# Row maxima by small reductions on scaled minima, and the maxima, the queries' stacking and the tail's turns moved by a unit

## The chip, the cores and the metric

The kernel runs as one program on the eight cores of one Trainium2 chip. Each core has its own engines: TensorE for matmuls (its rows are named PE, its weight loads PEld), VectorE (DVE), ScalarE (ACT), GpSimd (POOL) and SyncE (SP), which here only issues DMAs. The cores don't exchange data. The time of a run is that of the slowest core, in microseconds (us) of device time.

## The reference, cut to what matters

```python
def attn(query, key, value, in_proj, out_proj):           # (8, 1024, 512), 16 heads of 32
    q, k, v = split(query @ in_proj.T)                    # key and value inputs are not used
    scores = (q / sqrt(32)) @ k.T                         # causal mask
    return softmax(scores) @ v @ out_proj.T

x = x + attn(layernorm(x), ...)
x = x + ffn(layernorm(x), ...)    # 8 steps of a gated cell c = f*c + i*g, then tanh(x @ wo.T + c @ uo.T + bo)
```

In the second half the token axis plays the batch of the cell and the batch axis (8) its time.

## The kernel before, in words

**Tiling.** Each core owns 128 of the 1024 query tokens of every one of the 8 batches (b) and computes keys and values for all 1024. Heads are handled in groups of four, so there are 4 groups (g) a batch and 32 groups (n = 4b + g) in all. A group has 8 units (u), one for each 128 keys. All float32 operands of matmuls are split into a high and a low float16 part, so that a product takes three matmuls.

**One group.** While group n's scores, exponentials and products with the values run unit by unit, TensorE also computes, between them, the keys of group n+2, a quarter of the next batch's values, the row maxima of group n+1, and, in fixed units, one stage of the previous batch's tail (output projection, second layer norm).

**Order of work.** It is written out by hand: `timeline()` makes one list of steps, and each engine runs those of its steps in the order of that list. An engine that waits for a semaphore holds up everything behind it in its own list. `MAX_AT`, `TAIL`, `KEYS_AT` and `VALUES_AT` say in which unit a step is put.

**The row maxima** (`max_chunk`, six matmuls per group, called c0 to c5 here). c0 and c1 cover the late half of the keys for two pairs of heads (line 868, `ks` and `qs` as operands), c2 to c5 the early half, one head each (line 874). They go to two PSUM banks in turn (`MAXB + count % 2`), so each waits until DVE has read the one two before it (`max_read`). c0 also waits for `k_stacked` and `q_stacked`. DVE reads each with a `tensor_tensor_reduce` (lines 1469 and 1472) that adds the mask and takes the maximum. Ahead of c2's read it copies the two columns of `mx_late` into `mx_from`, with two `tensor_copy` of 64 x 2 float32 (lines 1466 and 1467), since c2 to c5 start from those values. In unit 6 `max_parts` scales the four maxima by -1/32768 and splits them into two float16 parts (lines 1482 and 1483), and late in unit 7 `max_rows` (line 884) turns them by a matmul, which ACT copies into `qs` (line 1079) before group n+1's first scores.

**Keys.** `keys(n+2, half, part)`: half 0 is made in unit 0, half 1 in units 1 and 2. ACT copies the high part (line 1060) and DVE subtracts for the low part (`keys_low`, line 1442) in units 1 and 3, each into `kstage`. After the second half SP issues 12 DMAs (line 641) that stack `kstage` into `ks`. Group n+2's c0 comes one group later, and ACT may overwrite `kstage` only when these 12 have landed.

**Queries.** In unit 7 of g 0 the next batch's queries are made; in unit 0 of g 1 (`queries_low`) DVE makes their low part and SP issues 12 DMAs (line 650) that stack them into `qs`. They are needed first by c0 in g 3. SP's list holds these, the 12 key stacks of every group, and the loads and stores of all else, in one order.

**Work banks.** Three PSUM banks are handed out in turn, in the order in which steps finish (`work_uses`): key halves, values, queries, the heads' turn, the projection, the second norm's turn. `take(use)` makes PE wait until the use three before it has been read. For the keys that is `k_done`, the end of `keys_low`. `values_in(b+1, t, 0)` takes its bank in units 3 and 5 and finishes in 4 and 6.

**The tail** of batch b-1: `heads_turn` (line 778) and `project_out` (line 767, 12 matmuls) in units 1 and 2 of g 1, `add_own` (DVE line 1513) in unit 6, `ln2_stats` in unit 7, then in g 2 `ln2_apply`, `ln2_high`, `ln2_low` (line 1498) and `ln2_turn` (line 778) in units 0 to 2.

Of the kernel before, what the change touches and what calls it, by code (L numbers as in the profile page):

```python
# [66 lines left out]
MAX_AT = {1: (0,), 2: (1, 2), 3: (3,), 4: (4,), 5: (5,)}  # L67
# [6 lines left out]
TAIL = {"heads_norm": (0, 6), "heads_high": (0, 7), "heads_low": (1, 0), "heads_turn": (1, 1), "project_out": (1, 2),  # L74
        "add_own": (1, 6), "ln2_stats": (1, 7), "ln2_apply": (2, 0), "ln2_high": (2, 0), "ln2_low": (2, 1),
        "ln2_turn": (2, 2)}
# [51 lines left out]
def timeline():  # L128
# [3 lines left out]
    def add(*step):  # L132
        steps.append(step)
# [48 lines left out]
    add("queries_low", 0)  # L182
    add("weight_turn", 3)
# [35 lines left out]
    for n in range(GROUPS):  # L219
        b, g = divmod(n, NG)  # L220
        for u in range(UNITS):
# [35 lines left out]
            if (g, u) == (1, 0) and b + 1 < B:  # L257
                add("queries_low", b + 1)
            for stage, at in TAIL.items():
                if b and (g, u) == at:  # L260
                    add(stage, b - 1)
# [85 lines left out]
def build(nc, a):  # L347
    with ExitStack() as ctx:
# [200 lines left out]
        def _(sp):  # L549
# [94 lines left out]
            def queries_low(b):  # L644
# [3 lines left out]
                for r, l in enumerate((0, 1, 0)):  # L648
                    for h in range(HG):
# [72 lines left out]
            def output(b):  # L722
# [6 lines left out]
                 "queries_low": queries_low, "masks": masks, "piece_top": piece_top, "piece_low": piece_low,  # L729
# [449 lines left out]
        def _(pool):  # L1179
            def constants():  # L1180
# [5 lines left out]
                nc.gpsimd.memset(mx_from[:, :], MASKED).then_inc(made, 1)  # L1186
# [121 lines left out]
        def _(dve):  # L1308
# [142 lines left out]
            def max_chunk(n, k):  # L1451
# [9 lines left out]
                if k == HG // 2:  # L1461

                    dve.wait_ge(max_read, count)
                    late = mx_late[LATE:P, :], mx_late[0:LATE, :]
                    by_pair = mx_from[LATE:P, :].rearrange("p (k s) -> p s k", s=2)
                    nc.vector.tensor_copy(by_pair[:, 0], late[0])
                    after(nc.vector.tensor_copy(by_pair[:, 1], late[1]))
                if k < HG // 2:
                    nc.vector.tensor_tensor_reduce(unmaxed[:, count % 2], ps[:, MAXB + count % 2, :], mask_q[:, HALF:T], 1.0,  # L1469
                                                   MASKED, ALU.add, ALU.max, mx_late[:, k:k + 1]).then_inc(max_read, 1)  # L1470
                else:
                    nc.vector.tensor_tensor_reduce(unmaxed[:, count % 2], ps[:, MAXB + count % 2, :], mask_q[:, 0:HALF], 1.0,  # L1472
                                                   mx_from[:, h:h + 1], ALU.add, ALU.max, mxall[:, h:h + 1]
                                                   ).then_inc(max_read, 1)

            def max_parts(n):
# [5 lines left out]
                after(nc.vector.tensor_scalar(by_head[:, 0], mxall[:, :], -1.0 / SHIFT_ROW, None, ALU.mult))  # L1482
# [192 lines left out]
```

## Time and profile before

| | |
|---|---|
| times of the runs | 881.45, 881.75, 883.68 us; median 881.75 us |
| the profiled execution | 882.0 us, of which core 1, the slowest, spans 880.2 us |
| spans of the cores | 868.3 to 880.2 us |
| busy share on core 1 | PE 85%, DVE 65%, ACT 53%, POOL 43% |
| mean granted TensorE clock | 0.958 to 0.968 on the cores |
| chain that ended last | PE 39%, SP's queue 17%, DVE 15%, DMA 11% |

Times count from the first instruction of the core. The scores of group 0 begin at 95 us, group 31 ends at about 728 us, and the cell's steps fill the rest, with PE busy without a gap from 749 to 861 us. In the middle a group takes about 20 us. A row of the timeline gives start, duration, engine, line and operation; a bracket gives the idle time of that engine just before it, and who ended it.

### The profile page before, as it was taken

Reading aid. Unit: us, or ns where it says so; the run is one execution under the profiler, and the core shown is the slowest. Engines: PE = TensorE matmul, PEld = TensorE weight load, DVE = VectorE, ACT = ScalarE, POOL = GpSimd, SP = SyncE. Lnnn points to the kernel's source line nnn. Section 1 sums busy time; section 2 is a strip of 40 time slices with the busy share of each in tenths; the row PEclk is TensorE's granted clock in tenths of the full one; section 3 lists DMA queues with packets and bytes.
Section 4 is the critical chain, followed back from the end, with each engine's and each line's share of the span. In section 5 each row is a group of like instructions: output and inputs, shape, how many; then the busy total and the mean of one; then the engine's idle time right before and its main releaser. Section 6 shows DMA issues by size and latency. Waiting matters only on the chain.

```text
span 880.2 us, 21001 instructions; the slowest of 8 cores (868.3 to 880.2 us)
## 1 busy us (share of the span) xinstructions
PE 747.3 (85%) x8242; PEld 476.0 (54%) x8242; DVE 572.4 (65%) x1220; ACT 462.1 (53%) x940; POOL 381.0 (43%) x374
## 2 busy tenths in 40 slices
PE   1576779798889999989898898899978998999992
PEld 0242345454446455544554454446544568999991
DVE  5785956984875888598668768665534525344347
ACT  3323546554655666666566766666746553233223
POOL 5425526754754575375446545752323330000002
PEclk9989899999999999999998999999999999999997
DMA  8636164555466465655664555534835600300002
GB/s 261 193 71 188 43 190 129 175 150 168 132 179 201 119 191 151 200 143 172 176 182 130 171 151 157 168 94 123 282 98 168 212 29 14 122 2 2 2 3 96
DMA packets 74658, 119.71 MB, mean 136 GB/s; under 512 B 26176, under 2 KB 37440, under 8 KB 72512
## 3 DMA queue, kind: packets, MB, share of 16 engines
q1 hardware_dynamic: 74560, 118.37, 45.7%
q8 instruction: 66, 1.08, 0.5%
q14 instruction: 32, 0.26, 0.1%
HBM read 75.28 MB, written 14.74 MB: 102 GB/s over the span
## 4 chain that ended last, share of the span: by engine, by line
PE 39%; SPq 17%; DVE 15%; DMA 11%; issue 8%; POOL 6%; ACT 3%; DVEq 0%; ACTq 0%; POOLq 0%
PE ps L767 31%; SPq L641 13%; DMA ks<-kstage 3%; POOL pt L1283 2%; PE ps L919 2%; DVE xt L1423 2%; DMA xt<-in_x_t 2%; SPq L650 2%; PE ps L901 2%; DMA piece<-in_w_ff 1%; POOL xn L1276 1%; DMA moments<-moments_dram 1%; PE ps L868 1%; POOL xt L1266 1%; PE ps L874 1%
## 5 line engine op out<-in xcount | busy, mean ns | idle before, releaser
L1283 POOL TENSOR_TENSOR pt<-p,pt 128x512 f16<-128x512 f32 (+7 forms) x256 | 204.4, 804 | 283.9 <-ACT p L1096 283.3
L767 PE MATMUL ps<-xn,w_in 128*128 128x512 f16 (+1 forms) x1152 | 219.9, 338 | 2.0 <-DVE xn L1363 1.8
L767 PE MATMUL ps<-w_in,xn 128*128 128x512 f16 x768 | 189.5, 386 | 0.9 <-DVE xn L1432 0.7
L1093 ACT ACTIVATE pt<-ps,exp_scale 128x512 f16<-128x512 f32 (+7 forms) x256 | 127.8, 499 | 93.6 <-PE ps L903 93.5
L767 PEld LDWEIGHTS ps<-xn,w_in 128*128 128x128 f16 x1152 | 90.4, 101 | 86.0 <-issue 24.3
L1096 ACT ACTIVATE p<-ps,exp_scale 128x512 f32<-128x512 f32 (+7 forms) x256 | 128.4, 502 | 2.8 <-POOL pt L1283 2.8
L919 PEld LDWEIGHTS ps<-v,pt 128*128 128x128 f16 x2048 | 95.6, 98 | 47.6 <-issue 4.0
L1472 DVE CUSTOM_DVE_ANT_0 unmaxed<-ps,mask_q,mx_from 128x512 bf16<-128x512 f32 x128 | 93.6, 748 | 40.8 <-PE ps L874 39.2
L767 PEld LDWEIGHTS ps<-w_in,xn 128*128 128x128 f16 x768 | 73.6, 99 | 79.0 <-issue 5.8
L919 PE MATMUL ps<-v,pt 128*128 128x65 f16 x2048 | 105.7, 194 | 0.7 <-POOL pt L1283 0.3
L1469 DVE CUSTOM_DVE_ANT_0 unmaxed<-ps,mask_q 128x512 bf16<-128x512 f32 x64 | 43.7, 685 | 70.1 <-PE ps L868 70.1
L901 PE MATMUL ps<-qs,ks 128*128 128x128 f16 (+7 forms) x1024 | 78.9, 197 | 9.2 <-ACT qs L1079 7.7
L1153 ACT ACTIVATE xs<-ps,gate_bias,gate_scale 128x128 f32<-128x128 f32 x96 | 37.0, 454 | 80.9 <-PE ps L767 80.9
L1073 ACT ACTIVATE v<-ps 128x512 f16<-128x512 f32 x64 | 39.2, 612 | 62.8 <-PE ps L767 62.8
L767 PE MATMUL ps<-kstage,w_in 128*128 128x128 f16 x1152 | 69.2, 221 | 0.0
L874 PE MATMUL ps<-ks,qs 96*128 96x512 f16 x128 | 49.8, 392 | 22.5 <-DVE mx_late L1469 12.5
L767 PE MATMUL ps<-v,xn 128*128 128x128 f16 x1152 | 68.4, 219 | 0.0
L767 PEld LDWEIGHTS ps<-kstage,w_in 128*128 128x128 f16 x1152 | 66.4, 99 | 0.2
L901 PEld LDWEIGHTS ps<-qs,ks 128*128 128x128 f16 x1024 | 52.7, 98 | 24.8 <-ACT qs L1079 20.2
L767 PEld LDWEIGHTS ps<-v,xn 128*128 128x128 f16 x1152 | 65.4, 98 | 0.2
L1266 POOL TENSOR_TENSOR xt<-xt,moments 128x1024 f32<-128x1024 f32 x25 | 59.8, 2392 | 10.0 <-DMA moments<-moments_dram 5.5
L1298 POOL TENSOR_TENSOR pt<-pt,xt 128x512 f32<-128x512 f32 x4 | 6.0, 1502 | 129.3 <-ACT xt L1169 129.3
(138 smaller groups left out, 1013.9 us busy)
## 6 DMA issues: line engine op xcount, KB each, us to landing
ks<-kstage SPq DMA_DIRECT2D x384, 64.0 KB, 2.0
piece<-in_w_ff SPq DMA_DIRECT2D x64, 256.0 KB, 4.2
xt<-in_x_t SPq DMA_DIRECT2D x26, 512.0 KB, 4.9
xs<-in_x_nat SPq DMA_DIRECT2D x24, 512.0 KB, 6.3
ff_dram<-piece_parts SPq DMA_DIRECT2D x32, 256.0 KB, 3.3
moments<-moments_dram SPq DMA_DIRECT2D x7, 1024.0 KB, 7.7
pt<-in_x_nat SPq DMA_DIRECT2D x8, 512.0 KB, 8.8
xn<-ff_dram SPq DMA_DIRECT2D x4, 1024.0 KB, 10.1
```

What stands on the lines that cost most here:

```text
L641: sp.dma_start(ks_v[r * D:(r + 1) * D, n % K_SLOTS, h], kstage_v[h * D:(h + 1) * D, l]).then_inc(k_stacked, 16)
L767: last = nc.tensor.matmul(out, lhs(x, e), rhs(y, e), start=start and e == 0 and k == 0, stop=stop and e == EC - 1 and k == len(PASSES) - 1 ...
L874: nc.tensor.matmul(ps[:, MAXB + count % 2, :], qs[0:3 * D, b % 2, g, h, :], ks_v[0:3 * D, n % K_SLOTS, h, 0:HALF], start=True, stop=True). ...
L901: nc.tensor.matmul(bank[:, h, 0:NQ - u * OWN], ks_v[:, n % K_SLOTS, h, u * P:(u + 1) * P], qs[:, b % 2, g, h, u * OWN:NQ], start=h == 0, s ...
L919: last = nc.tensor.matmul(bank[:, h], pt_v[:, u, l, h, :], v_v[:, b % 2, u, g * HG + h, :], start=(u, h, l) == (0, 0, 0), stop=(u, h, l) = ...
L1073: nc.scalar.activation(v_v[:, b % 2, t, :, 0:D], work(use).rearrange("p (h d) -> p h d", h=H), ACT.Copy).then_inc(v_high, 1)
L1093: nc.scalar.activation(pt_v[:, u, 0, :, u * OWN:NQ], bank, ACT.Exp, scale=exp_scale[:, 0:1])
L1096: nc.scalar.activation(p32[:, count % 2, :, 0:columns], bank, ACT.Exp, scale=exp_scale[:, 0:1]).then_inc(exp_done, 1)
L1266: nc.gpsimd.tensor_tensor(chunk_at(b, e), chunk_at(b, e), moments_v[:, 0], ALU.subtract).then_inc(centered, 1)
L1283: nc.gpsimd.tensor_tensor(pt_v[:, u, 1, :, u * OWN:NQ], p32[:, count % 2, :, 0:NQ - u * OWN], pt_v[:, u, 0, :, u * OWN:NQ], ALU.subtract). ...
L1469: nc.vector.tensor_tensor_reduce(unmaxed[:, count % 2], ps[:, MAXB + count % 2, :], mask_q[:, HALF:T], 1.0, MASKED, ALU.add, ALU.max, mx_l ...
L1472: nc.vector.tensor_tensor_reduce(unmaxed[:, count % 2], ps[:, MAXB + count % 2, :], mask_q[:, 0:HALF], 1.0, mx_from[:, h:h + 1], ALU.add, ...
```

## The change

- `max_chunk` computes minima of the scaled, negated scores: the scale -1/32768 goes into the `tensor_tensor_reduce`, with `min` for `max`, and `mx_from` and the start value change sign accordingly.
- The two `tensor_copy` ahead of c2's read become two `tensor_reduce` over one element each.
- In `max_parts` the `tensor_scalar` becomes a `tensor_reduce` over one element (it rounds to float16), the `scalar_tensor_tensor` a `tensor_tensor`.
- `MAX_AT`: c0 moves from unit 1 to unit 2, ahead of the keys' matmuls there, c1 behind them; c2 goes from unit 2 to 3, c3 from 3 to 4; c4 goes from 4 to 5, where it comes ahead of the values' matmuls, and c5 stays in unit 5, now behind them.
- The queries' 12 stacking DMAs are issued in two parts of 6, in unit 0 of g 1 and unit 0 of g 2.
- The tail: `heads_turn` to (1, 2), `project_out` to (1, 3), `add_own` to (1, 5), `ln2_stats` to (1, 6), `ln2_apply` to (1, 7), `ln2_turn` to (2, 3), as (g, u).

```diff
-MAX_AT = {1: (0,), 2: (1, 2), 3: (3,), 4: (4,), 5: (5,)}
+MAX_AT = {2: (0, 1), 3: (2,), 4: (3,), 5: (4, 5)}
...
-TAIL = {"heads_norm": (0, 6), "heads_high": (0, 7), "heads_low": (1, 0), "heads_turn": (1, 1), "project_out": (1, 2),
-        "add_own": (1, 6), "ln2_stats": (1, 7), "ln2_apply": (2, 0), "ln2_high": (2, 0), "ln2_low": (2, 1),
-        "ln2_turn": (2, 2)}
+TAIL = {"heads_norm": (0, 6), "heads_high": (0, 7), "heads_low": (1, 0), "heads_turn": (1, 2), "project_out": (1, 3),
+        "add_own": (1, 5), "ln2_stats": (1, 6), "ln2_apply": (1, 7), "ln2_high": (2, 0), "ln2_low": (2, 1),
+        "ln2_turn": (2, 3)}
+STACK_QUERIES_AT = ((1, 0), (2, 0))
...
+            if (g, u) in STACK_QUERIES_AT and b + 1 < B:
+                add("queries_stack", b + 1, STACK_QUERIES_AT.index((g, u)))
...
-            def queries_low(b):
+            def queries_stack(b, part):
...
-                    for h in range(HG):
+                    for h in range(part * HG // 2, (part + 1) * HG // 2):
...
-                nc.gpsimd.memset(mx_from[:, :], MASKED).then_inc(made, 1)
+                nc.gpsimd.memset(mx_from[:, :], -MASKED).then_inc(made, 1)
...
-                    late = mx_late[LATE:P, :], mx_late[0:LATE, :]
+                    late = mx_late[LATE:P, :].unsqueeze(2), mx_late[0:LATE, :].unsqueeze(2)
                     by_pair = mx_from[LATE:P, :].rearrange("p (k s) -> p s k", s=2)
-                    nc.vector.tensor_copy(by_pair[:, 0], late[0])
-                    after(nc.vector.tensor_copy(by_pair[:, 1], late[1]))
+                    nc.vector.tensor_reduce(by_pair[:, 0], late[0], AX_X, ALU.max)
+                    after(nc.vector.tensor_reduce(by_pair[:, 1], late[1], AX_X, ALU.max))
                 if k < HG // 2:
-                    nc.vector.tensor_tensor_reduce(unmaxed[:, count % 2], ps[:, MAXB + count % 2, :], mask_q[:, HALF:T], 1.0,
-                                                   MASKED, ALU.add, ALU.max, mx_late[:, k:k + 1]).then_inc(max_read, 1)
+                    nc.vector.tensor_tensor_reduce(unmaxed[:, count % 2], ps[:, MAXB + count % 2, :], mask_q[:, HALF:T],
+                                                   -1.0 / SHIFT_ROW, -MASKED, ALU.add, ALU.min, mx_late[:, k:k + 1]
+                                                   ).then_inc(max_read, 1)
                 else:
-                                                   mx_from[:, h:h + 1], ALU.add, ALU.max, mxall[:, h:h + 1]
-                                                   ).then_inc(max_read, 1)
+                                                   -1.0 / SHIFT_ROW, mx_from[:, h:h + 1], ALU.add, ALU.min,
+                                                   mxall[:, h:h + 1]).then_inc(max_read, 1)
...
-                after(nc.vector.tensor_scalar(by_head[:, 0], mxall[:, :], -1.0 / SHIFT_ROW, None, ALU.mult))
-                nc.vector.scalar_tensor_tensor(by_head[:, 1], mxall[:, :], -1.0 / SHIFT_ROW, by_head[:, 0], ALU.mult,
-                                               ALU.subtract).then_inc(max_split, 1)
+                after(nc.vector.tensor_reduce(by_head[:, 0], mxall[:, :].unsqueeze(2), AX_X, ALU.max))
+                nc.vector.tensor_tensor(by_head[:, 1], mxall[:, :], by_head[:, 0], ALU.subtract).then_inc(max_split, 1)
```

## Rows read from the trace of the kernel before

**Rows 1.** Stretches of core 1: length, busy time (instructions) of each engine, clock, DMA.

```profile
114.00:720.00 606.00, 539.57 (x5406) 305.24 (x5403) 414.25 (x863) 369.76 (x761) 318.13 (x318) 0.97 0.55 161
459.40:481.90 22.50, 19.78 (x169) 10.19 (x169) 19.40 (x33) 14.29 (x28) 15.90 (x14) 0.85 0.46 133
```

**Rows 2.** PE's waits from 114 to 720 us: line, releaser, total, times, longest.

```profile
PE ps L868 <- DMA ks<-kstage: 26.1, 15, 4.9
PE ps L874 <- DVE mx_late L1469: 11.4, 9, 2.8
PE ps L874 <- DVE mxall L1472: 9.7, 12, 1.4
PE ps L884 <- DVE mparts L1483: 4.8, 3, 2.1
PE ps L778 <- DVE parts L1498: 3.4, 4, 1.3
```

**Rows 3.** Timeline, SP's queue and PE's c0, around groups 13 to 15.

```profile
361.19 9.04 SPq L650 DMA_DIRECT2D qs<-qstage  x12
371.59 7.36 SPq L641 DMA_DIRECT2D ks<-kstage  x12
...
391.65 8.24 SPq L641 DMA_DIRECT2D ks<-kstage  x12
...
401.40 0.41 PE L868 MATMUL ps<-ks,qs 96*64 96x512 f16 x2 [1.21 <-DMA ks<-kstage]
```

**Rows 4.** Timeline of group 14 (g 2): PE and DVE at the row maxima.

```profile
380.44 0.41 PE L868 MATMUL ps<-ks,qs 96*64 96x512 f16 x2 [1.02 <-DMA ks<-kstage]
...
383.35 0.68 DVE L1469 CUSTOM_DVE_ANT_0 unmaxed<-ps,mask_q 128x512 bf16<-128x512 f32 x1
...
387.42 1.27 DVE L1466 COPY mx_from<-mx_late 64x2 f32<-64x2 f32 x1
388.71 0.85 DVE L1467 COPY mx_from<-mx_late 64x2 f32<-64x2 f32 x1
...
390.41 0.39 PE L874 MATMUL ps<-ks,qs 96*128 96x512 f16 x1 [0.98 <-DVE mxall L1472]
```

**Rows 5.** Small and reducing DVE operations by line: count, ns min/median/max.

```profile
L1466 DVE COPY mx_from<-mx_late x32: 165/641/2002, 70.8 to 695.7; 64x2 f32<-64x2 f32 x32
...
L1482 DVE TENSOR_SCALAR mparts<-mxall x32: 159/172/2308, 87.8 to 704.8; 128x4 f16<-128x4 f32 x32
...
L1531 DVE TENSOR_REDUCE piece_tops<-piece x32: 652/673/689, 101.7 to 325.5; 128x1 f32<-128x512 f32 x32
```

**Rows 6.** Timeline at the first `max_parts`, before group 0.

```profile
86.73 3.32 POOL L1266 TENSOR_TENSOR v<-v,moments 128x1024 f32<-128x1024 f32 x1
...
87.77 2.31 DVE L1482 TENSOR_SCALAR mparts<-mxall 128x4 f16<-128x4 f32 x1
90.11 2.04 DVE L1483 SCALAR_TENSOR_TENSOR mparts<-mxall,mparts 128x4 f16<-128x4 f32 x1
...
92.30 0.27 PE L884 MATMUL ps<-ident,mparts 128*32 128x128 f16 x1 [10.90 <-DVE mparts L1483]
```

**Rows 7.** Timeline of group 13 (g 1), unit 3: PE, and DVE's answer.

```profile
367.74 0.38 PE L874 MATMUL ps<-ks,qs 96*128 96x512 f16 x1
367.96 1.46 PE L767 MATMUL ps<-w_in,xn 128*128 128x512 f16 x6
...
368.16 0.75 DVE L1472 CUSTOM_DVE_ANT_0 unmaxed<-ps,mask_q,mx_from 128x512 bf16<-128x512 f32 x1 [1.62 <-PE ps L874]
...
368.83 0.69 DVE L1442 TENSOR_TENSOR kstage<-ps,kstage 128x512 f16<-128x512 f32 x1
```

**Rows 8.** Timeline of group 13, from c5 to `max_rows`.

```profile
371.55 0.38 PE L874 MATMUL ps<-ks,qs 96*128 96x512 f16 x1
...
373.80 0.46 DVE L1483 SCALAR_TENSOR_TENSOR mparts<-mxall,mparts 128x4 f16<-128x4 f32 x1
...
375.45 0.23 PE L884 MATMUL ps<-ident,mparts 128*32 128x128 f16 x1
```

More of the change, by code:

```diff
@@ L182, in timeline @@
     add("queries_low", 0)
+    add("queries_stack", 0, 0)
+    add("queries_stack", 0, 1)
     add("weight_turn", 3)
@@ L728, in _ @@
                  "moments_in": moments_in, "load_chunk": load_chunk, "keys_low": keys_low,
-                 "queries_low": queries_low, "masks": masks, "piece_top": piece_top, "piece_low": piece_low,
+                 "queries_stack": queries_stack, "masks": masks, "piece_top": piece_top, "piece_low": piece_low,
                  "heads_norm": heads_norm, "add_own": add_own,
@@ L1463, in max_chunk @@
                     dve.wait_ge(max_read, count)
-                    late = mx_late[LATE:P, :], mx_late[0:LATE, :]
+                    late = mx_late[LATE:P, :].unsqueeze(2), mx_late[0:LATE, :].unsqueeze(2)
                     by_pair = mx_from[LATE:P, :].rearrange("p (k s) -> p s k", s=2)
-                    nc.vector.tensor_copy(by_pair[:, 0], late[0])
-                    after(nc.vector.tensor_copy(by_pair[:, 1], late[1]))
+                    nc.vector.tensor_reduce(by_pair[:, 0], late[0], AX_X, ALU.max)
+                    after(nc.vector.tensor_reduce(by_pair[:, 1], late[1], AX_X, ALU.max))
                 if k < HG // 2:
-                    nc.vector.tensor_tensor_reduce(unmaxed[:, count % 2], ps[:, MAXB + count % 2, :], mask_q[:, HALF:T], 1.0,
-                                                   MASKED, ALU.add, ALU.max, mx_late[:, k:k + 1]).then_inc(max_read, 1)
-                else:
-                    nc.vector.tensor_tensor_reduce(unmaxed[:, count % 2], ps[:, MAXB + count % 2, :], mask_q[:, 0:HALF], 1.0,
-                                                   mx_from[:, h:h + 1], ALU.add, ALU.max, mxall[:, h:h + 1]
-                                                   ).then_inc(max_read, 1)
+                    nc.vector.tensor_tensor_reduce(unmaxed[:, count % 2], ps[:, MAXB + count % 2, :], mask_q[:, HALF:T],
+                                                   -1.0 / SHIFT_ROW, -MASKED, ALU.add, ALU.min, mx_late[:, k:k + 1]
+                                                   ).then_inc(max_read, 1)
+                else:
+                    nc.vector.tensor_tensor_reduce(unmaxed[:, count % 2], ps[:, MAXB + count % 2, :], mask_q[:, 0:HALF],
+                                                   -1.0 / SHIFT_ROW, mx_from[:, h:h + 1], ALU.add, ALU.min,
+                                                   mxall[:, h:h + 1]).then_inc(max_read, 1)
             def max_parts(n):
```

## The prediction

> **What bounds the kernel now.** I read the stretches first. From 114 to 720 us PE is busy 539.6 of 606 us, DVE 414, ACT 370 and POOL 318 [rows 1]. PE is the engine that is nearly full, and every other step hangs on it, so what can be won there is its idle time, 606 - 539.6 = 66.4 us. The waits of PE say where that lies [rows 2]: 26.1 us ahead of c0, for the stacked keys; 11.4 + 9.7 us ahead of c1 to c5, for DVE to read a bank; 4.8 us ahead of `max_rows`; 3.4 us ahead of a turn. These five make 55.4 us. Nothing of the change touches the projections or the cell's steps after 728 us, where the order stays as it is.
>
> Then I read the timeline of single groups, to see why each wait is there. In group 14 kl (the second `keys_low`) ended at about 391.6 us, SP's 12 stacks ran from 391.65 to 399.9, and the next group's c0, in unit 1, waited 1.21 us until 401.40 [rows 3]. In group 13 the queries' 12 DMAs held SP from 361.2 to 370.2, and the stacks began only at 371.59 and ended at 378.95; the c0 after them waited 1.02 us [rows 3, 4]. So c0's wait is a chain: kl, 8 us of issue on SP, some 2 us of landing.
>
> The DVE's rows show small copies of 64 x 2 elements that take 1.27 and 0.85 us, with c4's matmul waiting 0.98 us behind them [rows 4]. The same copy takes 0.165 us at best and 0.64 us at the median [rows 5]. They last until a POOL operation ends: at the start POOL works from 86.73 to 90.05 us, and a `tensor_scalar` of four elements begun at 87.77 ends at 90.08 [rows 6]. Reductions don't show this: 32 of them on 512 elements lie between 0.652 and 0.689 us, all taken while POOL works as much as elsewhere [rows 5].
>
> The Trainium skill states the same in SBUF — State Buffer, section "Who interferes with whom": copies and `tensor_scalar` can enter a mode that takes the port pair that GpSimd uses, `tensor_reduce` never does on this chip, and an operation with two SBUF inputs contends as well. By that rule the trace agrees, and it speaks against one piece of the change: the new `tensor_tensor` in `max_parts` still has two SBUF inputs. Another rule, in VectorE: DVE Perf Modes, section "Rules for kernel authors", calls `tensor_reduce` the slowest DVE operation on a hot path; the price by it would be one element a cycle, which is nothing on one or two elements, so the sum is the same by either.
>
> **The change, part by part.** All sums are made against the profiled execution, 882.0 us, 0.25 us over the median of 881.75; I carry them over unchanged.
>
> (a) *c0 a unit later, kl sooner, queries in two parts.* c0 goes from 2.1 us into its group to about 4.1 (a unit without maxima is 1.3 us of keys and 0.5 of the rest). In unit 3 kl came behind the reads of c2 and c3; now only c2's is ahead of it and the copies are short, which is 0.75 us of a read [rows 7] and up to 1.8 us of copies sooner (1.27 + 0.85 against two of 0.165) [rows 4, 5]. In g 1 SP is held by 6 instead of 12 DMAs, half of 9.04 us [rows 3]. So slack of about 2 us plus 1 to 2 us is set against 15 waits of 1.7 us on average; only the longest, 4.9 us, where SP was held by a store of the weights' pieces, should leave something. I take 26.1 to 4: **-22 us**, bounds -26 and -16.
>
> What hides behind it: ACT may overwrite `kstage` only when the stacks have landed, at the start of the next group. That wait stays on ACT, and PE can run to unit 3 before it needs ACT's exponentials of unit 1, so it costs PE nothing as long as the stacks land within some 5 us of the group's start. The second 6 query DMAs, in g 2, go out while SP is free until kl, and their first user is in g 3; the loads behind them have about a group of slack. Cost zero.
>
> (b) *The small steps.* The waits of line 874 for `mxall` are c4 waiting for c2's read behind the copies [rows 4]. With c4 in unit 5 and c2 in unit 3, and reads that start at once, I take 9.7 to 2: **-7.7 us** (-9.7 to -4).
>
> (c) *The turn of the second norm a unit later* removes its wait for `parts` [rows 2]: **-3.4 us** (-3.4 to 0). `heads_turn` a unit later had nothing to gain.
>
> (d) *The start.* PE waits 10.9 us for the first `max_parts`, in which a `tensor_scalar` of 2.31 and then a step of 2.04 us each sit out a POOL operation [rows 6]. The reduction ends at about 87.95, the second step then still waits for POOL's end at 90.05: about 90.1 instead of 92.15. **-2.0 us** (-2.3 to 0).
>
> (e) *c2 behind c0.* c2 must wait for c0's read. In group 14 that read began 2.9 us after its matmul [rows 4], since DVE had a backlog of norm, scaling and pieces from the group's start. With c0 at 4.1 and c2 at 6.2 us, and c0's read not before 7 to 8.5 us into such a group, I expect c2 to wait 1 to 2 us in five or six groups of g 2, and as before in groups 1 and 5, where DVE waits for a transfer (the 2.8 us of [rows 2]). 11.4 becomes 13.5: **+2 us** (-4 to +14).
>
> (f) *c5 behind the values' matmuls.* c5 comes 1.46 us later against `max_rows`, and in g 1 `add_own` (0.7 us) now stands ahead of `max_parts`. In group 13 the distance was 3.9 us, of which 1.2 us was spare [rows 8]; now it is 2.5 us with 0.7 us more work in it, or about 0.5 us short, in each of seven g 1 groups, and the groups that had lost 4.8 us lose about as much as before. **+4 us** (-1 to +9). `ln2_stats` and `ln2_apply` come sooner, behind `max_parts`, in a g whose DVE has idle time; zero.
>
> (g) *A work bank.* Before, `heads_turn` was finished ahead of the second key half, so the values' matmuls of unit 3 in g 1 took the bank of the turn. Now the order of uses is key half 0, key half 1, turn, projection, values. The values take the bank of key half 1 and wait for `k_done`, that is for kl, which stands on DVE behind c2's read. In group 13 these matmuls came 0.22 us after the maxima's matmul of that unit began; DVE's read began 0.42 us after it, and kl ended 0.69 us after 368.83, or 1.78 us after it [rows 7]. Two short reductions add 0.38 us (twice 0.165 [rows 5] and the gaps). The wait is 1.78 + 0.38 - 0.22 = 1.95 us, with nothing on PE to cover it: `project_out`, the products with the values and the next scores are all behind it in PE's list. It falls in each g 1 with both a tail and next values, six groups (5, 9, ..., 25): **+11.7 us** (+10 to +14).
>
> Sum: -22 - 7.7 - 3.4 - 2 + 2 + 4 + 11.7 = -17.4 us, so 882.0 - 17.4 = **864.6 us**. PE would then still be idle some 50 us of the loop. The granted clock is 0.97 over the loop and 0.85 in the worst group [rows 1]: it falls to the lower level (1.2 GHz) for short times after stalls. Fewer stalls could give some of that back, the new ones in g 1 could take some. I take 0, bounds -5 and +4.
>
> **The rivals.**
> - *DVE keeps up (chance 0.2).* The new stall in g 1 gives DVE and ACT 2 us to catch up, reads of c0 aren't late, (e) is -4 and (f) 0, the clock gives 3 back: 882.0 - 22 - 7.7 - 3.4 - 2 - 4 + 11.7 - 3 = about 852 us. For it: DVE is busy only 414 of 606 us. Against it: in g 2 it is busy 19.4 of 22.5 us [rows 1].
> - *The stacks are late all the same (0.1).* PE arrives sooner, so each step of the chain kl, stack, landing is asked for sooner, and the landing lies behind larger transfers: half of c0's 26.1 us stays, as in the wait of 4.9 us. That is +9 on the forecast, about 874 us.
> - *The reads pile up ahead of c2 (0.1), the case on the other side.* c0 and c1 are now read in one unit, behind the first `keys_low` and whatever DVE has from the group's start, and c2 needs c0's read one unit on. If c2 waits in all groups and not in some, the gain is gone at (17.4 + 2) / 28 = 0.7 us a group more; at the 1 us that group 14 would show it is +28 - 2 = +26 us: 890 us. For it: the late read in group 14 [rows 4]. Against it: in group 13 DVE's reads began 0.42 us after the matmul, having waited 1.62 us for it [rows 7].
> - That the reductions don't escape POOL would cost (b) and (d), about 9 us, and (a) a little: 875 us. The rows of reductions speak against it, and I count it within the second rival's range.
>
> **How the numbers follow.** The forecast has 0.6, the rivals 0.2, 0.1 and 0.1. The bounds of the terms, taken as independent (half-widths 5, 3, 2, 1, 9, 5, 2 and 4.5 us), give about 13 us either way; cut to eight in ten that reaches from 852 to 877, and I set 850 to 877 to hold the first rival. A difference of under 0.3% (2.6 us) can't be told from no change in this kernel. Faster than 879.1 us are the forecast, the first two rivals and little else, 0.86; within 0.3% and slower share the third rival's 0.1 and the forecast's tail: 0.06 and 0.08.
>
> **What the profile after would show.** (a) PE's waits for the stacked keys at some 4 us, with the stacks in g 1 starting when kl ends. (b) Two reductions of about 0.16 us in every group, and PE's waits for `mxall` under 3 us. (d) `max_rows` at about 90.3 instead of 92.30 us. (e) PE's waits for `mx_late` around 13 us, mostly in g 2. (f) Waits of `max_rows` near 9 us, in g 1 about 0.5 us each, with the second step of `max_parts` still reaching 2 us at times. (g) Six waits of about 2 us of line 767 for DVE line 1442, in unit 3 of g 1; if they are not there, the forecast is 12 us too high. What would make it wrong above all is (e), the one term whose bounds lie far apart.

## The result, and the profile after

The changed kernel takes 878.69 us at the median against 883.26 us for the kernel before in the same session: a ratio of 0.9949, with a 95% interval of 0.9924 to 0.9974. It is faster by 0.5%, some 4.5 us, where 17 us were forecast, and the median lies just above the predicted range, which ended at 877 us.

The page of after, and its list of cores (span, mean granted TensorE clock):

```profile
span 881.5 us, 21007 instructions; the slowest of 8 cores (861.0 to 881.5 us)
...
PE 748.0 (85%) x8242; PEld 472.7 (54%) x8242; DVE 534.8 (61%) x1220; ACT 460.5 (52%) x940; POOL 380.2 (43%) x374
```

```profile
core 1: 866.5 us, clock 0.960
core 2: 881.5 us, clock 0.949
```

VectorE has lost 4 points of its share, and PE, the bound, is as busy as it was. The profiled execution of after took 883.2 us, 4.5 us more than its median, and its cores lie 20 us apart where those of before lay 12 apart. One core against one core would mislead here. In some executions the cores of a die are granted a lower clock and take longer: the ratios leave these out and the medians don't, and in the profiled executions of c5_early and bank_high cores 2 and 3 were granted only 0.93 to 0.94, so that their spans, busy times and clocks below are too unfavourable. So the sums below are means over the eight cores: the mean span went from 874.3 to 870.5 us, PE's busy time from 746.5 to 744.1, and its idle time from 127.8 only to 126.3 us.

Core 1 from 114 to 720 us, for [rows 1]: the stretch, and PE's waits (line, releaser; total, times, longest), for [rows 2].

```profile
114.00:720.00 606.00, 541.64 (x5573) 307.60 (x5571) 380.98 (x871) 372.20 (x771) 317.49 (x322) 0.97 0.55 160
```

```profile
PE ps L879 <- DVE mx_late L1474: 15.6, 7, 6.2
PE ps L889 <- DVE mparts L1489: 14.2, 11, 1.7
PE ps L772 <- DVE kstage L1447: 11.9, 7, 2.1
PE ps L906 <- ACT qs L1084: 8.2, 7, 2.1
PE ps L873 <- DMA ks<-kstage: 6.2, 1, 6.2
```

The same code stands five lines further down than in the kernel before (c0 and c1 in line 873, c2 to c5 in 879). The 26.1 us for the stacked keys are 6.2, in one wait. In their place stand 14.2 us ahead of `max_rows`, 11.9 us for `kstage` by line 772 (a work bank), and 15.6 us ahead of c2, in 7 waits of up to 6.2 us where 9 of up to 2.8 us had made 11.4. The gain went into new waits.

Three stretches show how. Group 13, unit 3, of core 1, for [rows 7]:

```profile
363.31 0.38 PE L879 MATMUL ps<-ks,qs 96*128 96x512 f16 x1
...
363.73 0.15 DVE L1471 TENSOR_REDUCE mx_from<-mx_late 64x2 f32<-64x2 f32 x1 [0.48 <-PE ps L879]
363.89 0.15 DVE L1472 TENSOR_REDUCE mx_from<-mx_late 64x2 f32<-64x2 f32 x1
364.08 0.75 DVE L1478 CUSTOM_DVE_ANT_0 unmaxed<-ps,mask_q,mx_from 128x512 bf16<-128x512 f32 x1
364.75 0.69 DVE L1447 TENSOR_TENSOR kstage<-ps,kstage 128x512 f16<-128x512 f32 x1
...
365.50 1.47 PE L772 MATMUL ps<-w_in,xn 128*128 128x512 f16 x6 [1.80 <-DVE kstage L1447]
```

The values' matmuls, which followed the maxima's matmul of their unit by 0.22 us in [rows 7], now wait 1.80 us until `keys_low` has read its bank. The two small steps take 0.15 us each.

The same group from c5 to `max_rows`, for [rows 8]:

```profile
373.19 0.38 PE L879 MATMUL ps<-ks,qs 96*128 96x512 f16 x1
...
374.89 0.74 DVE L1518 SCALAR_TENSOR_TENSOR x<-ps,y_scale,x_own 128x512 f32<-128x512 f32 x1
375.08 2.35 POOL L1271 TENSOR_TENSOR xt<-xt,moments 128x1024 f32<-128x1024 f32 x1
375.55 0.15 DVE L1488 TENSOR_REDUCE mparts<-mxall 128x4 f16<-128x4 f32 x1
375.74 1.72 DVE L1489 TENSOR_TENSOR mparts<-mxall,mparts 128x4 f16<-128x4 f32 x1
...
377.60 0.22 PE L889 MATMUL ps<-ident,mparts 128*32 128x128 f16 x1 [1.72 <-DVE mparts L1489]
```

The second step of `max_parts` begins 0.66 us after POOL's `center` (line 1271, a subtraction for a later batch's norm) and ends 0.03 us after it. `max_rows` came 3.9 us after c5 before, without a wait; it now comes 4.4 us after it, 1.72 of them a wait.

Group 9 on core 2, the slowest:

```profile
284.37 0.41 PE L873 MATMUL ps<-ks,qs 96*64 96x512 f16 x2
...
294.31 0.69 DVE L1536 TENSOR_REDUCE piece_tops<-piece 128x1 f32<-128x512 f32 x1 [10.31 <-DMA piece<-in_w_ff]
294.91 0.68 DVE L1474 CUSTOM_DVE_ANT_0 unmaxed<-ps,mask_q 128x512 bf16<-128x512 f32 x1
...
295.66 0.61 PE L879 MATMUL ps<-ks,qs 96*128 96x512 f16 x1 [8.17 <-DVE mx_late L1474]
```

c0 was in its bank at 284.8, but DVE stood idle for 10.31 us for a piece of the weights that comes ahead of c0's read in its list. c2 paid 8.17 us for it.

### The profile page after: what moved, and what is told of

Read it like the earlier page. It is cut to its first block, busy times and chain, and to the rows that moved or that the text cites. A ratio compares the mean times of both kernels' runs of the same rounds, so it can differ in the third digit from the quotient of the medians.

```text
span 881.5 us, 21007 instructions; the slowest of 8 cores (861.0 to 881.5 us)
## 1 busy us (share of the span) xinstructions
PE 748.0 (85%) x8242; PEld 472.7 (54%) x8242; DVE 534.8 (61%) x1220; ACT 460.5 (52%) x940; POOL 380.2 (43%) x374
## 4 chain that ended last, share of the span: by engine, by line
PE 47%; DVE 15%; SPq 12%; DMA 11%; issue 7%; POOL 5%; ACT 4%; DVEq 0%; ACTq 0%; POOLq 0%
PE ps L772 37%; SPq L646 9%; DMA piece<-in_w_ff 4%; PE ps L924 3%; PE ps L906 2%; PE ps L879 2%; DMA ks<-kstage 2%; POOL pt L1288 2%; DVE xt L1428 2%; DMA moments<-moments_dram 1%; DVE mparts L1489 1%; DVE kstage L1447 1%; POOL xn L1281 1%; DVE unmaxed L1474 1%; DMA moments_dram<-token_moments 1%
## 5 line engine op out<-in xcount | busy, mean ns | idle before, releaser
L1288 POOL TENSOR_TENSOR pt<-p,pt 128x512 f16<-128x512 f32 (+7 forms) x256 | 202.2, 798 | 285.9 <-ACT p L1101 285.5
L772 PE MATMUL ps<-xn,w_in 128*128 128x512 f16 (+1 forms) x1152 | 223.3, 342 | 2.0 <-DVE xn L1368 1.8
L1101 ACT ACTIVATE p<-ps,exp_scale 128x512 f32<-128x512 f32 (+7 forms) x256 | 129.2, 505 | 14.7 <-POOL pt L1288 14.6
L772 PEld LDWEIGHTS ps<-xn,w_in 128*128 128x128 f16 x1152 | 92.3, 102 | 79.6 <-issue 18.2
L924 PEld LDWEIGHTS ps<-v,pt 128*128 128x128 f16 x2048 | 93.2, 98 | 50.8 <-issue 6.3
L1447 DVE TENSOR_TENSOR kstage<-ps,kstage 128x512 f16<-128x512 f32 x64 | 43.9, 686 | 58.2 <-ACT kstage L1065 58.2
L879 PE MATMUL ps<-ks,qs 96*128 96x512 f16 x128 | 49.7, 391 | 27.7 <-DVE mx_late L1474 26.3
```

The source lines that it names most:

```text
L772: last = nc.tensor.matmul(out, lhs(x, e), rhs(y, e), start=start and e == 0 and k == 0, stop=stop and e == EC - 1 and k == len(PASSES) - 1 ...
L879: nc.tensor.matmul(ps[:, MAXB + count % 2, :], qs[0:3 * D, b % 2, g, h, :], ks_v[0:3 * D, n % K_SLOTS, h, 0:HALF], start=True, stop=True). ...
L924: last = nc.tensor.matmul(bank[:, h], pt_v[:, u, l, h, :], v_v[:, b % 2, u, g * HG + h, :], start=(u, h, l) == (0, 0, 0), stop=(u, h, l) = ...
L1101: nc.scalar.activation(p32[:, count % 2, :, 0:columns], bank, ACT.Exp, scale=exp_scale[:, 0:1]).then_inc(exp_done, 1)
L1288: nc.gpsimd.tensor_tensor(pt_v[:, u, 1, :, u * OWN:NQ], p32[:, count % 2, :, 0:NQ - u * OWN], pt_v[:, u, 0, :, u * OWN:NQ], ALU.subtract). ...
L1447: nc.vector.tensor_tensor(kstage_v[:, 1, cols], work(USE["keys", n, half]), kstage_v[:, 0, cols], ALU.subtract).then_inc(k_done, 1)
```

## The experiments

All numbers in this table but the ratios are of one profiled execution of each kernel, in us, as means over its eight cores; the waits are those of PE from 96 to 690 us. Ratios are to the kernel before, timed in the same session. Its median was 883.26 us in the session of after; 880.04 in that of bank_back to moves_only; 885.63 in that of bank_high to c5_early; and 881.90 in the last, from turn_back on, which ran on another chip than the two before. Where kernels of different sessions are compared, the ratios are the firmer ground.

| kernel | ratio (95%) | span | PE busy | PE idle | clock | stacked keys | `mx_late` | `max_rows` | bank |
|---|---|---|---|---|---|---|---|---|---|
| before | 1 | 874.3 | 746.5 | 127.8 | 0.963 | 26.3 | 11.3 | 5.4 | 0 |
| after | 0.9949 (0.9924 to 0.9974) | 870.5 | 744.1 | 126.3 | 0.958 | 6.9 | 19.8 | 14.7 | 11.7 |
| bank_back | 0.9692 (0.9653 to 0.9732) | 843.5 | 736.3 | 107.2 | 0.969 | 6.4 | 12.6 | 14.8 | 0 |
| high_only | 0.9882 (0.9850 to 0.9914) | 862.8 | 744.6 | 118.2 | 0.960 | 6.9 | 22.4 | 1.1 | 11.8 |
| steps_only | 0.9718 (0.9680 to 0.9755) | 848.5 | 742.3 | 106.3 | 0.965 | 19.1 | 10.7 | 1.1 | 0 |
| moves_only | 1.0161 (1.0122 to 1.0199) | 886.2 | 748.9 | 137.3 | 0.952 | 8.4 | 21.8 | 16.2 | 12.2 |
| bank_high | 0.9637 (0.9591 to 0.9684) | 841.1 | 743.6 | 97.5 | 0.961 | 7.3 | 16.6 | 1.1 | 0 |
| combined | 0.9591 (0.9534 to 0.9648) | 836.1 | 738.8 | 97.3 | 0.968 | 8.1 | 13.8 | 0.2 | 0 |
| steps_max_at | 0.9663 (0.9620 to 0.9705) | 843.2 | 739.8 | 103.4 | 0.969 | 5.7 | 8.8 | 6.4 | 0 |
| c5_early | 0.9658 (0.9608 to 0.9707) | 847.9 | 745.5 | 102.3 | 0.957 | 6.6 | 16.6 | 0.9 | 0 |
| turn_back | 0.9779 (0.9732 to 0.9826) | 852.3 | 741.7 | 110.6 | 0.963 | 6.4 | 17.6 | 14.6 | 0 |
| no_split | 0.9626 (0.9591 to 0.9662) | 839.7 | 737.1 | 102.5 | 0.970 | 3.4 | 10.1 | 13.8 | 0 |
| best | 0.9618 (0.9581 to 0.9654) | 838.1 | 736.7 | 101.4 | 0.970 | 7.8 | 12.5 | 0.7 | 0 |
| best_loads | 0.9576 (0.9531 to 0.9621) | 835.2 | 738.5 | 96.7 | 0.970 | 1.0 | 11.8 | 0.7 | 0 |

The column of `mx_late` holds the waits of c2 for DVE's read of c0, and those of c3 for the read of c1. On core 1 they are all c2's in after and bank_back, and 7 of 10 are c3's in before.

### bank_back: the turn and the projection one unit back

```diff
-TAIL = {..., "heads_turn": (1, 2), "project_out": (1, 3),
+TAIL = {..., "heads_turn": (1, 1), "project_out": (1, 2),
```

> The changed kernel with the turn of the heads and the projection back in units 1 and 2 of g 1, so that the values' matmuls of unit 3 take the turn's bank again and not that of the second key half. If the bank is what holds them, the six or seven waits of line 772 for DVE line 1447 (11.1 to 12.2 us a core) are gone and the time falls by 8 to 12 us against the changed kernel, to about 868. Rival: the values would wait anyway, for ACT or DVE that are late in that unit, or the stall comes back as a longer wait of c2 or of max_rows; then PE's idle time in the loop and the time stay within 3 us of the changed kernel.

Measured: ratio 0.9692, median 853.43 us. The bank's waits are gone, all 11.7 us, but the mean span fell by 27.0 us. PE's idle time fell by 19.1 and its busy time by 7.8 us at the same 8242 matmuls, with the clock up from 0.958 to 0.969. 7.2 us of the idle time came from c2's waits, which are for another bank. By the ratios, without these two entries of the order the change brings 3.1%, with them 0.5%. And more than the bank was in them.

### turn_back: only the turn back, the projection still a unit later

```diff
-TAIL = {..., "heads_turn": (1, 2), "project_out": (1, 3),
+TAIL = {..., "heads_turn": (1, 1), "project_out": (1, 3),
```

> The changed kernel with only the heads' turn back in unit 1 of g 1; the projection stays in unit 3. The values' matmuls then take the turn's bank, as in the kernel before, so their waits for the second key half (11.7 us a core) must be gone. With turn and projection both back the kernel won 26.6 us on the median. If the bank is all of it, this kernel reaches the same, near 0.969 of the kernel before. Rival: the 12 matmuls of the projection, which stood between c1 and c2, were also the cover for DVE's late reads in groups 1, 5, 9; without them PE's waits for mx_late stay near 20 us (12.6 with both back), and the ratio is 0.975 to 0.983.

Measured: ratio 0.9779; mean span 852.3 us, 18.2 under after and 8.8 over bank_back. The bank's waits are gone here too, but c2's remain at 17.6 us against 12.6. So the turn's place decides the bank, and the projection's place most of what c2 waits more: on the mean of the cores turn_back loses 3.2 us in group 5 and 4.3 in group 9 where bank_back loses 1.2 and 0.6, and in the other groups it loses no more than bank_back. In turn_back, core 1, group 5:

```profile
197.83 0.41 PE L873 MATMUL ps<-ks,qs 96*64 96x512 f16 x2
...
203.00 0.61 PE L879 MATMUL ps<-ks,qs 96*128 96x512 f16 x1 [4.24 <-DVE mx_late L1474]
...
205.96 3.58 PE L772 MATMUL ps<-w_o,turned 128*128 128x512 f16 x12
```

And in bank_back, the same group:

```profile
195.35 0.41 PE L873 MATMUL ps<-ks,qs 96*64 96x512 f16 x2
195.69 2.76 PE L772 MATMUL ps<-w_o,turned 128*128 128x512 f16 x12
...
198.71 0.38 PE L879 MATMUL ps<-ks,qs 96*128 96x512 f16 x1
```

The 12 matmuls of the projection stood between c1 and c2 and gave DVE 2.8 us to get to c0's read. One unit later they stand behind c2, and the wait is bare. Not all of the 4.24 us is the missing cover: the transfer that DVE stood idle for ended 3.83 us after c1 began here and 0.94 us after it in bank_back, and the 12 matmuls hide 2.8 us at most. The same 12 took 3.58 us behind it: the clock granted from 203 to 210 us was 0.67, which is partly the lower level of 1.2 GHz, against 1.00 from 194 to 201 us in bank_back, where PE had no pause. That is where part of the busy time goes.

### high_only: `max_parts` without its second step

```diff
-                after(nc.vector.tensor_reduce(by_head[:, 0], mxall[:, :].unsqueeze(2), AX_X, ALU.max))
-                nc.vector.tensor_tensor(by_head[:, 1], mxall[:, :], by_head[:, 0], ALU.subtract).then_inc(max_split, 1)
+                nc.vector.tensor_reduce(by_head[:, 0], mxall[:, :].unsqueeze(2), AX_X, ALU.max).then_inc(max_split, 1)
```

> The changed kernel without the second step of max_parts: the low part of the row shifts is left out (the shift is then rounded to float16, the same for all keys of a row). If the waits of max_rows (13 to 17 us a core, 1.7 us in each g 1) come from that step's wait for POOL, they fall below 4 us, and the time by 7 to 12 us, to about 869. Rival: c5 is simply too near to max_rows, whatever the step costs; then half of the waits or more stay, at some 1 us each, and the time falls by less than 4 us.

Measured: ratio 0.9882, against 0.9949 for after. `max_rows`' waits fell from 14.7 to 1.1 us, the mean span by 7.7. Of the 13.6 us that these waits gave up, c2's took back 2.6 and ACT's copy of the rows into `qs` 4.5 (6.1 to 10.6 us), as PE reaches the next group's first scores sooner. The step is the cause of the waits, and about 60% of it can be won.

### steps_only and moves_only: the two halves of the change

steps_only is the schedule of before (`MAX_AT`, `TAIL`, all 12 query DMAs at once) with the new arithmetic. moves_only is after with the old kinds of operation in it:

```diff
-                    nc.vector.tensor_reduce(by_pair[:, 0], late[0], AX_X, ALU.max)
-                    after(nc.vector.tensor_reduce(by_pair[:, 1], late[1], AX_X, ALU.max))
+                    nc.vector.tensor_copy(by_pair[:, 0].unsqueeze(2), late[0])
+                    after(nc.vector.tensor_copy(by_pair[:, 1].unsqueeze(2), late[1]))
...
-                after(nc.vector.tensor_reduce(by_head[:, 0], mxall[:, :].unsqueeze(2), AX_X, ALU.max))
+                after(nc.vector.tensor_scalar(by_head[:, 0], mxall[:, :], 1.0, None, ALU.mult))
```

> The kernel before with the small steps alone (reductions and scaled minima), nothing moved. By the forecast's terms (b) and (d) and a part of (a): PE's waits of line 874 for mxall fall from about 10 us to 3, the start comes 2 us sooner, the second key half is ready up to 1.8 us sooner: 6 to 12 us faster than the kernel before. Rival: the short steps only hand the time to the next wait, that for the stacked keys, which grows; then the time is within 2 us of the kernel before.

> The changed kernel with copies and a tensor_scalar in place of the three small reductions (scaled minima kept), so all moves and none of the small steps. If the moves cost what the traces show (bank 12 us, max_rows 10, c2 5 to 13) and win the waits for stacked keys (20 us), it is within 6 us of the kernel before, and some 5 to 12 us slower than the changed kernel. Rival: with the moves made the small steps no longer matter, since c4 comes two units behind c2; then it equals the changed kernel within 2 us.

Measured: 0.9718 and 1.0161. The small steps alone are worth 2.8%, 26 us of the mean span; the moves alone cost 1.6%. The two don't quite add up: 0.9718 x 1.0161 is 0.9875 and the whole is 0.9949. PE's waits on core 1 from 96 to 690 us, first in steps_only, then in moves_only:

```profile
PE ps L874 <- DMA ks<-kstage: 18.0, 13, 3.1
PE ps L907 <- ACT qs L1085: 10.7, 9, 2.4
PE ps L880 <- DVE mx_late L1475: 7.5, 6, 2.7
```

```profile
PE ps L879 <- DVE mx_late L1474: 26.8, 11, 8.0
PE ps L889 <- DVE mparts L1489: 17.2, 13, 1.9
PE ps L772 <- DVE kstage L1447: 12.4, 7, 2.6
```

(In steps_only the code stands one line further down than in after: c0 and c1 are in line 874.) steps_only has no `mxall` waits in this list (9.8 us before), 7 us less for the stacked keys and 4 us less ahead of `max_rows`. moves_only wins the keys (26.3 to 8.4) and pays for them in three places. The steps were taken for 7.7 + 2.0 us and for a part of (a), and they carry the whole gain. steps_only has the scaled minima with them; moves_only keeps the minima too, so there the kinds of operation alone make the difference to after, 2.1%.

### steps_max_at: the maxima's move with the steps, and nothing else

```diff
-MAX_AT = {1: (0,), 2: (1, 2), 3: (3,), 4: (4,), 5: (5,)}
+MAX_AT = {2: (0, 1), 3: (2,), 4: (3,), 5: (4, 5)}
```

(against steps_only)

> The small steps and the new places of c0 to c5, with the tail and the queries' stacking as in the kernel before. If these places win the waits for stacked keys (19 us on the kernel with the small steps alone) and lose some 14 us at max_rows, it is within 5 us of that kernel, 852 to 857, and close to the changed kernel with the bank put back. Rival: without the split of the queries the stacks of g 1 stay late, the waits for stacked keys stay above 12 us, and it is slower than the small steps alone, above 860.

Measured: 0.9663 against 0.9718 for steps_only. The waits for the stacked keys fall from 19.1 to 5.7 us, and c2's to 8.8, the least of all runs: with the tail where it was, c2's later place costs nothing. `max_rows` goes from 1.1 to 6.4 us, less than half of what was expected. Only 5 us of the mean span is left of a wait that is 13.4 us shorter, and the intervals of the two ratios overlap.

### c5_early: c5 back ahead of the values' matmuls

```diff
-MAX_AT = {2: (0, 1), 3: (2,), 4: (3,), 5: (4, 5)}
+MAX_AT = {2: (0, 1), 3: (2,), 4: (3, 4), 5: (5,)}
```

(against bank_back)

> The changed kernel with the bank put back and c4 in unit 4, behind the values' matmuls, so that c5 comes ahead of them in unit 5 as before. The low part stays. If max_rows waits since c5 comes 1.5 us later, its waits fall from 15 to about 5 us and the time to 846 to 849. Rival: the wait is only for POOL's 2.35 us operations, which the second step meets wherever it is; then the waits stay above 10 us and the time at 853.

Measured: 0.9658; `max_rows`' waits fall from 14.8 to 0.9 us with no operation left out. Timeline of group 13:

```profile
359.31 2.35 POOL L1271 TENSOR_TENSOR xt<-xt,moments 128x1024 f32<-128x1024 f32 x1
...
362.11 0.15 DVE L1488 TENSOR_REDUCE mparts<-mxall 128x4 f16<-128x4 f32 x1
362.29 0.17 DVE L1489 TENSOR_TENSOR mparts<-mxall,mparts 128x4 f16<-128x4 f32 x1
...
362.86 2.35 POOL L1271 TENSOR_TENSOR xt<-xt,moments 128x1024 f32<-128x1024 f32 x1
...
363.59 0.23 PE L889 MATMUL ps<-ident,mparts 128*32 128x128 f16 x1
```

The step falls between two of POOL's operations and takes 0.17 us instead of 1.72. So the waits of `max_rows` need c5 close by and POOL's operation. They need a third thing, which steps_max_at shows: c5 stands as late there as in after, but `add_own` is still in unit 6, behind the steps. Core 1, group 13 of steps_max_at (`max_parts` is in lines 1489 and 1490 there):

```profile
354.54 0.15 DVE L1489 TENSOR_REDUCE mparts<-mxall 128x4 f16<-128x4 f32 x1
354.72 0.17 DVE L1490 TENSOR_TENSOR mparts<-mxall,mparts 128x4 f16<-128x4 f32 x1
354.73 2.39 POOL L1272 TENSOR_TENSOR xt<-xt,moments 128x1024 f32<-128x1024 f32 x1
354.90 0.75 DVE L1519 SCALAR_TENSOR_TENSOR x<-ps,y_scale,x_own 128x512 f32<-128x512 f32 x1
```

The second step is just ahead of `center`, and `add_own` (line 1519) comes behind it. In after the 0.74 us of `add_own` come first, and the step begins 0.66 us into `center`. no_split below, which differs from steps_max_at only in the places of `add_own`, `ln2_stats`, `ln2_apply` and `ln2_turn`, has 13.8 us of these waits against 6.4. Most of c5_early's gain didn't come through: c2's waits rose by 4.0 us and those for ACT's copy by 3.6, and the ratio is only 0.0034 under bank_back's, with overlapping intervals.

### bank_high and combined: both causes out together

bank_high joins bank_back and high_only; combined also puts the pieces' maxima a unit later:

```diff
-TOPS_AT, TOPS_SKIP, SPLITS_AT, SCALE_LATER = (1, 6, 7), ((1, 1), (2, 1)), (0, 6), 4
+TOPS_AT, TOPS_SKIP, SPLITS_AT, SCALE_LATER = (2, 6, 7), ((1, 2), (2, 2)), (0, 6), 4
```

> The changed kernel with the heads' turn and the projection back in units 1 and 2 of g 1, and without the second step of max_parts (the low part of the row shifts is left out). Alone these two gave 26.6 and 9.2 us on the median. If they are two separate stalls on PE, together they give some 34 us or more: about 845. Rival: both are the same slack used twice, and the second gives less than 3 us on top of the first: 850 to 854.

> As the last, with the weight pieces' first reduction of unit 1 moved to unit 2, behind the reads of c0 and c1 (the low part of the row shifts is left out here too). In the changed kernel DVE waits 4 to 10 us in groups 5 and 9 for a piece's transfer ahead of c0's read, and PE's c2 waits for that (12 to 20 us a core in the loop). If c0's place behind that wait is the cause, PE's waits for mx_late fall by half and the time by 4 to 8 us more, to about 840. Rival: the transfer is simply late and whatever PE needs next from DVE waits as long; then no change against the kernel without the move.

Measured: 0.9637 and 0.9591. After bank_back (0.9692) each brings about 0.5%, with intervals that overlap their neighbours'. c2's waits are 16.6 and 13.8 us: the pieces' place takes some of it away, not most. On core 1 of combined the longest, 4.52 us, is in group 1, after DVE had stood idle 5.98 us for another transfer (`xs`, for the norms); the pieces' own waits of 2.31 and 4.46 us cost c2 nothing there.

### no_split: all 12 query DMAs in unit 0 of g 1

```diff
-STACK_QUERIES_AT = ((1, 0), (2, 0))
+STACK_QUERIES_AT = ((1, 0), (1, 0))
```

(against bank_back, both parts issued there)

> The changed kernel with turn and projection back, and all 12 of the queries' stacking DMAs in unit 0 of g 1 as in the kernel before. If the split is what lets the stacks of g 1 start when the keys are ready, PE's waits for stacked keys rise from 6.4 to about 12 us a core and the ratio from 0.969 to 0.975. Rival: with c0 a unit later there is slack enough, and nothing changes within 0.003.

Measured: 0.9626, and the waits for the stacked keys fell from 6.4 to 3.4 us where they should have risen. The split brings nothing, and by the means it costs some 4 us of span; the intervals of 0.9626 and 0.9692 overlap a little. The traces show where the 3 us of waits are: in one, in group 27, which takes 5.2 to 7.5 us on the cores of bank_back and 1.2 to 4.1 us in no_split. The keys that it waits for are stacked in group 26. SP's queue on core 1, first of bank_back, then of no_split:

```profile
581.26 3.81 SPq L655 DMA_DIRECT2D qs<-qstage  x6
...
593.89 7.87 SPq L646 DMA_DIRECT2D ks<-kstage  x12
```

```profile
593.08 8.49 SPq L647 DMA_DIRECT2D ks<-kstage  x12
```

In bank_back the second six query DMAs hold SP for 3.81 us ahead of a load of weights and a store of pieces, which the key stacks stand behind. The stacks begin 9.65 us after c1 of that group, and 5.55 us after it (at 587.53) in no_split.

### best and best_loads: the versions that the above points to

best is bank_back with c5 as in c5_early and the pieces' maxima as in combined, nothing left out. best_loads also issues a late load of weights in another unit, three units later in its group:

```diff
-ENDING = {(6, 0): (("load_ff", 0),), ...
+ENDING = {(6, 3): (("load_ff", 0),), ...
```

> Turn and projection back, c4 in unit 4 so that c5 comes ahead of the values' matmuls, and the weight pieces' first reduction in unit 2; nothing of the computation is left out. From the single steps (0.969 with the turn back, 0.966 with c5 early too) and the step from 0.964 to 0.959 by the pieces' reduction I expect 0.960 to 0.963, PE's waits of max_rows near 1 us. If the gains are the same slack used twice, 0.966.

> The last kernel with the first loads of the second half's weights issued in unit 3 of group 26, behind that group's key stacks, in place of unit 0. PE's one long wait for stacked keys (5 to 6.5 us on every core in group 27) should be gone if SP's list is what holds these stacks: 4 to 6 us faster than the last. Rival: the loads themselves fill the DMA engines whenever they come, or hold SP in front of the next stacks, and the wait moves to group 28; then no change.

Measured: best 0.9618 and best_loads 0.9576, the lowest ratio of a complete kernel here; the intervals of the two overlap. The long wait of c0 for its stacked keys in group 27, which nearly all runs with c0 in unit 2 have, is in best, core 1:

```profile
584.21 6.66 SPq L669 DMA_DIRECT2D ff_dram<-piece_parts  x1
...
591.63 8.00 SPq L646 DMA_DIRECT2D ks<-kstage  x12
```

```profile
603.27 0.64 PE L873 MATMUL ps<-ks,qs 96*64 96x512 f16 x2 [6.92 <-DMA ks<-kstage]
```

The store of the pieces stood 6.66 us at the head of SP's list, behind the load, and the 12 stacks behind it ended at 599.63. In best_loads they run from 586.14 to 593.94, c0 comes at 597.90 without a wait, and the keys' waits are 1.0 us on the mean of the cores instead of 7.8. ACT's copy into `qs` took 4.4 of these 6.8 us back (10.0 to 14.4).

## Why the prediction was right or wrong

Term by term, on the means of the eight cores from 96 to 690 us (the start apart):

| term | forecast | measured |
|---|---|---|
| (a) stacked keys | -22 (-26 to -16) | 26.3 to 6.9: -19.4 |
| (b) `mxall` | -7.7 (-9.7 to -4) | 9.8 to 1.4: -8.4 |
| (c) second norm's turn | -3.4 | 3.5 to about 0: -3.5 |
| (d) start | -2.0 | first `max_rows` at 89.9, then 87.9: -2.0 |
| (e) c2 behind c0 | +2 (-4 to +14) | 11.3 to 19.8: +8.5 |
| (f) c5 and `max_rows` | +4 (-1 to +9) | 5.4 to 14.7: +9.3 |
| (g) work bank | +11.7 (+10 to +14) | 0 to 11.7: +11.7 |
| ACT's copy into `qs` | none | 4.4 to 6.1: +1.7 |

The measured column sums to -2.1 us (two small waits outside it, for `ff_top` and for POOL's `pt`, add 2.2 us), and PE's idle time changed by -1.5. Five of the seven terms came out near their values. Two steps of the sum failed: (e), which took the waits at transfers to stay as before, by 6.5 us, and (f), which took a late second step of `max_parts` to cost 0.5 us, by 5.3 us. With (a), 2.6 us, and a wait that wasn't in the sum, 1.7 us, that is 16.1 us, of which (b) and (c) gave back 0.8: 15.3 of the 17.4 that were forecast.

**(a)** The chain kl, stacks, landing is right. What stays is one wait of 6.2 us on core 1 behind SP's list, as the prediction had it for its longest, and not 15 small ones. But steps_max_at reaches 5.7 us without the split queries and no_split 3.4: the queries' part of (a) was credited with slack that it doesn't give. And the second six query DMAs, put at no cost since the loads behind them had slack, did cost in group 26, where those loads stand ahead of the key stacks.

**(b), (d)** The small reductions don't wait for POOL, and the second step still does. Sources on core 2 (count, ns min/median/max), for [rows 5]:

```profile
L1471 DVE TENSOR_REDUCE mx_from<-mx_late x32: 151/151/153, 70.5 to 701.6; 64x2 f32<-64x2 f32 x32
```

```profile
L1489 DVE TENSOR_TENSOR mparts<-mxall,mparts x32: 165/167/2121, 86.2 to 707.6; 128x4 f16<-128x4 f32 x32
```

At the start the second step took 2.12 us, for [rows 6]:

```profile
84.55 3.32 POOL L1271 TENSOR_TENSOR v<-v,moments 128x1024 f32<-128x1024 f32 x1
85.60 0.14 DVE L1488 TENSOR_REDUCE mparts<-mxall 128x4 f16<-128x4 f32 x1
85.78 2.12 DVE L1489 TENSOR_TENSOR mparts<-mxall,mparts 128x4 f16<-128x4 f32 x1
...
88.05 0.27 PE L889 MATMUL ps<-ident,mparts 128*32 128x128 f16 x1 [7.02 <-DVE mparts L1489]
```

The Trainium skill's SBUF — State Buffer, section "Who interferes with whom", says this of both: a `tensor_reduce` never contends with GpSimd on trn2, and a `tensor_tensor` with two SBUF inputs does with a GpSimd instruction that reads SBUF, as `center` does. The trace agrees, at 0.15 us for the one wherever it falls and up to 2.12 us for the other. moves_only gives the price at work: with copies in the same places (542 ns at the median, 2140 at most) the kernel is 2.1% slower than after.

**(e)** The mechanism was named, DVE late for a transfer in groups 1 and 5, and "as before" was wrong where it mattered. By groups, on the mean of the cores, these waits went from 1.3 to 3.8 us in group 5 and from 0.6 to 4.7 in group 9, which is 6.7 of the 8.5 us; group 1, which has no projection, stayed at 5.3, and in g 2 the waits that the prediction looked for came to 0.3 us more (three of 1.13 us on core 1). Two things changed at the transfer. In the kernel before, c0's read stood ahead of it in DVE's list and only c1's behind it, so that the 2.8 us of [rows 2] in group 5 are a wait of c3; with c0 in unit 2 both reads stand behind it, and c2 waits. And PE had the 12 matmuls of the projection ahead of the matmul that waited. DVE waits at the transfer in every kernel, on core 1 in group 5 for 7.34 us before and 6.80 us in turn_back; PE paid 2.77 and 4.24 us for it. steps_max_at, with c0 in unit 2 and the projection where it was, has only 8.8 us of these waits, and turn_back against bank_back shows 5.0 us from the projection's entry alone, and 8.8 us of mean span. The prediction costed the turn's and the projection's move only by the bank, and never asked what `project_out` had been covering.

**(f)** The distance was right: without the wait `max_rows` would come 2.7 us after c5. The price was wrong. The step was taken to be 0.5 us late in each g 1, from distances alone. But with `add_own` ahead of it the step begins 0.66 us into POOL's `center`, and lasts as long as that: 1.72 us, in groups 5, 9, 13, 17 and 21 on every core. In group 25 the wait is 0.17 us, in 29 there is none. In group 13 of the kernel before it was the `tensor_scalar` that ended with `center`, and the second step, of 0.46 us in [rows 8], sat out a shorter operation of POOL. Groups 6, 10, 11, 14, 18 and 22 lose 4.2 us more than before, and groups 2 and 3, which had lost 3.8, lose 0.4. The prediction had said that the second step contends, and its sum used that at the start alone.

**(g)** The direct wait was forecast at 1.95 us in six groups, in unit 3 of g 1. On core 1 it is 1.80 to 2.07 us in these six, and a seventh of 0.80 us, which was not forecast, stands ahead of the last batch's projection in group 29. That the sums agree to the tenth is chance. Its consequences were not in the sum: turn_back, without it, has 18.2 us less mean span, of which 11.7 are the wait itself, 2.2 are c2's waits and 2.4 busy time. The clock was put at 0. It fell from 0.963 to 0.958, and against bank_back, where it is 0.969, the same matmuls cost 7.8 us more busy time.

**The rivals.** The late reads ahead of c2, the case on the slower side, happened in part: not in all groups, but in those where DVE waits for a transfer, at several us each. The reductions don't wait for POOL, so that rival is out. The stacks are not late either. DVE is less busy (381 of 606 us against 414) and still isn't on time, because it stands idle for transfers and not for lack of capacity: its busy share was no argument for the first rival.

What stays open: whether the undivided queries win by that one wait alone, why the transfers come later in one kernel than in another, and why the slowest core of after lies so far from the fastest.

## What to carry to other kernels

When a step is moved in a hand-written order, ask of it what it covers where it stands: a block of matmuls between a bank's filling and its next use is slack for the reader of that bank, and moving it is a change of two places. Ask of a DMA what stands behind it in its queue. Price an operation that can contend by what runs beside it at its new time, not by its usual duration. And where several edits go in together, measure them apart: here one half was worth 2.8%, the other cost 1.6%, and the whole looked like a small gain.

## What the hardware showed that was not expected

- Stalls cost more than their own length. In bank_back PE does the same 8242 matmuls in 7.8 us less busy time (736.3 against 744.1, means of the cores) at a mean clock of 0.969 instead of 0.958. Behind a pause of 4.24 us, 12 matmuls took 3.58 us that take 2.76 us without one.
- A small two-input step that begins during POOL's `center` ends within 0.03 us of it, whatever its own size: a step on 4 elements took 1.72 us when it began 0.66 us after `center`, and 0.17 us between two of POOL's operations.
- Of a wait that was removed, 40 to 60% came back elsewhere on PE's way: 13.6 us less ahead of `max_rows` gave 7.7 us of mean span, 6.8 us less for the stacked keys gave 2.9, and ACT's copy into `qs`, of 4.4 us before, grew to 10.6 and 14.4.
